# A decoder layer on one core: context and keys as fp16 pairs, the cross-attention tail moved to the key banks, and a new order of the second loop

## The edit

- The first loop gets a side job: each turn loads the next element's context, finds its largest magnitude (VectorE, then an all-reduce over partitions on GpSimd), takes a power of two from it, and stores the scaled context as an fp16 pair (high from ScalarE, low from VectorE) with two scale factors to `cx_dram`. The order of the first loop's steps is changed on every engine to take this in.
- The second loop loads that pair. `key_project` is three fp16 passes with the key weights as an fp16 pair; the scale is folded into the exponential. `context_transpose` transposes both halves in fp16. `key_out` still copies the transposed exponentials to `kext`; ScalarE then casts them to fp16 (`key_high`), GpSimd subtracts to get the low half (`key_low`), and `key_context` is three fp16 passes.
- The tail of the cross-attention (`attended`, `squares`, `row_norms`) uses the key banks `bk` in place of `bt`, and its second half runs one turn later; so the feed-forward's second half is two turns behind (`hb`). There is one more turn, and the order of the steps is new on every engine.

```diff
...
+C_UP = 2.0 ** 14
+K_UP = 14.0 * float(np.log(2.0))
+CXW = 2 * E + 4
...
+            def load_ctx(b):
+                if counts(b):
+                    sp.wait_ge(s_clo, b)
+                sp.sem_inc(s_passed_sp, 1)
+                sp.dma_start(cx[:, :], d["ctx"][bass.ds(b, 1), :, :].rearrange("o p e -> (o p) e")).then_inc(s_cx, 16)
+
+            def store_ctx(b):
+                sp.wait_ge(s_cdown, 2 * b + 2)
+                sp.sem_inc(s_passed_sp, 1)
+                sp.wait_ge(s_clo, b + 1)
+                sp.sem_inc(s_passed_sp, 1)
+                sp.dma_start(cx_dram[bass.ds(b, 1), :, :].rearrange("o p e -> (o p) e"), cx_all[:, :]).then_inc(s_cst, 16)
...
+            def ctx_all(b):
+                pool.wait_ge(s_cmax, b + 1)
+                pool.sem_inc(s_passed_pool, 1)
+                nc.gpsimd.partition_all_reduce(call[:, :], cmax[:, :], P, MAX).then_inc(s_call, 1)
...
+            def ctx_high(b):
+                if counts(16 * b):
+                    act.wait_ge(s_cst, 16 * b)
+                act.wait_ge(s_cup, b + 1)
+                nc.scalar.activation(cx_all[:, 0:E], cx[:, :], ACT.Identity, scale=cup[:, 0:1]).then_inc(s_chi, 1)
...
+            def ctx_max(b):
+                dve.wait_ge(s_cx, 16 * (b + 1))
+                nc.vector.tensor_reduce(cmax[:, :], cx[:, :], AX.X, ALU.max, apply_absolute_value=True).then_inc(s_cmax, 1)
+
+            def ctx_power(b):
+                dve.wait_ge(s_call, b + 1)
+                nc.vector.tensor_scalar(cpow[:, :].bitcast(I32), call[:, :].bitcast(I32), 0x7F800000, None,
+                                        ALU.bitwise_and).then_inc(s_cpow, 1)
+
+            def ctx_down(b):
+                if counts(16 * b):
+                    dve.wait_ge(s_cst, 16 * b)
+                dve.wait_ge(s_cpow, b + 1)
+                nc.vector.tensor_scalar(cdown, cpow[:, :], P_LEAST, 1.0 / C_UP, ALU.max, ALU.mult).then_inc(s_cdown, 1)
+
+            def ctx_up(b):
+                dve.wait_ge(s_cdown, 2 * b + 1)
+                nc.vector.tensor_scalar(kscale, cdown, shared["scale_k"][:, 0:1], None, ALU.mult).then_inc(s_cdown, 1)
+                nc.vector.reciprocal(cup[:, :], cdown).then_inc(s_cup, 1)
+
+            def ctx_low(b):
+                dve.wait_ge(s_chi, b + 1)
+                nc.vector.scalar_tensor_tensor(cx_all[:, E:2 * E], cx[:, :], cup[:, 0:1], cx_all[:, 0:E], ALU.mult,
+                                               ALU.subtract).then_inc(s_clo, 1)
+
             def ln2_statistics(g):
...
-            run(-1, True, False, False)
+            run(-1, True, True, False, False, False)
             if weights:
                 weights(0)
-            run(0, True, True, False)
+            run(0, True, True, True, False, False)
             if weights:
                 weights(1)
             if ready:
                 ready()
-            for i in range(1, 3):
-                run(i, True, True, True)
-            with eng.Fori(3, batches - 1) as i:
-                run(i, True, True, True)
-            run(batches - 1, False, True, True)
-            run(batches, False, False, True)
+            run(1, True, True, True, True, False)
+            run(2, True, True, True, True, True)
+            run(3, True, True, True, True, True)
+            with eng.Fori(4, batches - 2) as i:
+                run(i, True, True, True, True, True)
+            run(batches - 2, False, True, True, True, True)
+            run(batches - 1, False, False, True, True, True)
+            run(batches, False, False, False, True, True)
+            run(batches + 1, False, False, False, False, True)
+
+        def last_one(b):
+            return isinstance(b, int) and b == batches - 1
 
         def rows(ap, b):
             return ap[bass.ds(b, 1), :, :].rearrange("o p e -> (o p) e")
@@ -1053,10 +1169,12 @@
         @block.sync
         def _(sp):
             def load_ctx(kb):
-                if counts(4 * kb):
-                    sp.wait_ge(S["k_full"], 4 * kb)
+                if counts(kb):
+                    sp.wait_ge(S["kinv_ready"], kb)
+                    sp.sem_inc(S["passed_sp"], 1)
+                    sp.wait_ge(S["cxt_full"], 2 * kb)
                 sp.sem_inc(S["passed_sp"], 1)
-                sp.dma_start(cx[:, :], rows(d["ctx"], kb)).then_inc(S["cx_loaded"], 16)
+                sp.dma_start(cx_all[:, :], rows(cx_dram, kb)).then_inc(S["cx_loaded"], 16)
...
+            def key_low(b, s):
+                pool.wait_ge(S["kt_high"], 8 * b + s + 1)
+                if counts(8 * b + s + 1 - KRING):
+                    pool.wait_ge(S["a_full"], 8 * b + s + 1 - KRING)
+                r = s % KRING
+                nc.gpsimd.tensor_tensor(kxl[:, r, :], kext[:, r, :], kxh[:, r, :], ALU.subtract).then_inc(S["kt_low"], 1)
...
-                nc.scalar.activation(kexp[:, j, :], bk[:, :, :].rearrange("p a b -> p (a b)"), ACT.Exp, bias=kneg[:, j:j + 1],
-                                     accum_out=ksum[:, j:j + 1]).then_inc(S["k_exp"], 1)
+                nc.scalar.activation(kexp[:, j, :], bk[:, :, :].rearrange("p a b -> p (a b)"), ACT.Exp, bias=kbias[:, j:j + 1],
+                                     scale=kscale, accum_out=ksum[:, j:j + 1]).then_inc(S["k_exp"], 1)
...
                 act.wait_ge(S["kt_full"], 8 * b + s + 1)
                 if counts(8 * b + s + 1 - KRING):
+                    act.wait_ge(S["kt_low"], 8 * b + s + 1 - KRING)
+                nc.scalar.copy(kext[:, s % KRING, :], b_kt[:, :]).then_inc(S["kt_out"], 1)
+
+            def key_high(b, s):
+                act.wait_ge(S["kt_out"], 8 * b + s + 1)
+                if counts(8 * b + s + 1 - KRING):
                     act.wait_ge(S["a_full"], 8 * b + s + 1 - KRING)
-                nc.scalar.copy(kext[:, s % KRING, :], b_kt[:, :]).then_inc(S["kt_out"], 1)
+                nc.scalar.copy(kxh[:, s % KRING, :], kext[:, s % KRING, :]).then_inc(S["kt_high"], 1)
 
...
-                nc.scalar.copy(cxt[:, 4 * g:4 * g + 4, :].rearrange("p s c -> p (s c)"), b_kt[:, :]).then_inc(S["cxt_out"], 1)
+                nc.scalar.copy(cxt[:, g, :, :], b_kt16).then_inc(S["cxt_out"], 1)
...
-                nc.vector.tensor_reduce(kneg[:, j:j + 1], bk[:, :, :], AX.XY, ALU.max, negate=True).then_inc(S["k_max"], 1)
+                nc.vector.tensor_reduce(kneg[:, j:j + 1], bk[:, :, :], AX.XY, ALU.max, negate=True).then_inc(S["k_top"], 1)
+
+            def key_bias(b, j):
+                dve.wait_ge(S["k_top"], 4 * b + j + 1)
+                nc.vector.tensor_scalar(kbias[:, j:j + 1], kneg[:, j:j + 1], kscale, K_UP, ALU.mult, ALU.add).then_inc(S["k_max"], 1)
...
             def key_project(b, j):
                 if j == 0:
                     pe.wait_ge(S["cx_loaded"], 16 * (b + 1))
+                    if counts(2 * b - 2):
+                        pe.wait_ge(S["xt_ready"], 2 * b - 2)
                 if counts(4 * b + j):
                     pe.wait_ge(S["k_exp"], 4 * b + j)
+                cols = slice(j * P, (j + 1) * P)
                 for h in range(2):
-                    last = nc.tensor.matmul(bk[:, h, :], wk[:, j * P:(j + 1) * P], cx[:, h * BANK:(h + 1) * BANK],
-                                            start=True, stop=True)
+                    half = slice(h * BANK, (h + 1) * BANK)
+                    nc.tensor.matmul(bk[:, h, :], wk_hi[:, cols], cx_hi[:, half], start=True, stop=False)
+                    nc.tensor.matmul(bk[:, h, :], wk_lo[:, cols], cx_hi[:, half], start=False, stop=False)
+                    last = nc.tensor.matmul(bk[:, h, :], wk_hi[:, cols], cx_lo[:, half], start=False, stop=True)
                 last.then_inc(S["k_full"], 1)
 
-            def context_transpose(b, g, x):
+            def context_transpose(b, g):
                 if g == 0:
                     pe.wait_ge(S["cx_loaded"], 16 * (b + 1))
                 if g:
                     pe.wait_ge(S["cxt_out"], 2 * b + 1)
-                elif x:
-                    if counts(8 * b):
-                        pe.wait_ge(S["kt_out"], 8 * b)
-                for s in range(4 * g, 4 * g + 4):
-                    last = nc.tensor.transpose(b_kt[:, (s % 4) * P:(s % 4 + 1) * P], cx[:, s * P:(s + 1) * P], id32[:, :])
+                elif counts(8 * b):
+                    pe.wait_ge(S["kt_out"], 8 * b)
+                for s in range(NS):
+                    last = nc.tensor.transpose(b_kt16[:, s, :], (cx_hi, cx_lo)[g][:, s * P:(s + 1) * P], idh[:, :])
                 last.then_inc(S["cxt_full"], 1)
 
             def query_transpose(b, s):
-                if s == 0:
-                    if counts(2 * b):
-                        pe.wait_ge(S["xt_ready"], 2 * b)
                 if counts(8 * b + s):
                     pe.wait_ge(S["eq_out"], 8 * b + s)
                 pe.wait_ge(S["q_norm"], 8 * b + s + 1)
@@ -1638,8 +1821,6 @@
                 if s == 0:
                     pe.wait_ge(S["cxt_out"], 2 * b + 2)
                     pe.wait_ge(S["k_exp"], 4 * b + 4)
```

(208 more changed lines are left out.)

437 lines of the change are left out of this document (208 added, 229 removed).

## What the kernel has to compute

```python
def _L0_xattn_ref(q, k, v, Wq, Wk, Wv, Wo, bo, g):     # k = v = ctx
    qh = jnp.einsum('bcn,oc->bon', q, Wq).reshape(b, HEADS, DIM_HEAD, -1)
    kh = jnp.einsum('bcn,oc->bon', k, Wk).reshape(b, HEADS, DIM_HEAD, -1)
    vh = jnp.einsum('bcn,oc->bon', v, Wv).reshape(b, HEADS, DIM_HEAD, -1)
    qh = jax.nn.softmax(qh, axis=-2) * SCALE
    kh = jax.nn.softmax(kh, axis=-1)
    context = jnp.einsum('bhdn,bhen->bhde', kh, vh)
    out = jnp.einsum('bhde,bhdn->bhen', context, qh)
    out = out.reshape(b, HIDDEN, -1)
    out = jnp.einsum('bcn,oc->bon', out, Wo) + bo[None, :, None]
    norm = jnp.maximum(jnp.sqrt(jnp.sum(out * out, axis=1, keepdims=True)), 1e-12)
    return out / norm * g * np.sqrt(DIM)

x = x + attn(layernorm(x))
x = x + xattn(layernorm(x), ctx, ctx)
x = x + ffn(layernorm(x))
```

## Baseline

| what | value |
|---|---|
| median of 3 runs | 2822.94 us (2820.07 to 2823.62) |
| profiled execution | 2830.53 us, span 2828.4 us |
| granted clock of TensorE, mean | 0.983 |
| TensorE busy | 2611.0 us, 92% of the span |
| VectorE busy | 2009.0 us, 71% |
| ScalarE busy | 1684.8 us, 60% |
| GpSimd busy | 1104.8 us, 39% |
| first loop, TensorE busy in 400 to 500 us | 99.54 us |
| second loop, TensorE busy in 2000 to 2100 us | 95.51 us |

### Profiler output for the unedited kernel

How to read it: one execution, slowest core, us unless ns; L and a number is a source line. 1 busy time by engine, 2 the same in 40 slices (tenths; PEclk the granted TensorE clock), 3 DMA queues, 4 the chain that set the end, 5 groups by cost and what they waited for, 6 DMA issues and landing times.

```text
span 2828.4 us, 50158 instructions
## 1 busy us (share of the span) xinstructions
PE 2611.0 (92%) x15249; PEld 1457.6 (52%) x15312; DVE 2009.0 (71%) x3905; ACT 1684.8 (60%) x4214; POOL 1104.8 (39%) x907
## 2 busy tenths in 40 slices
PE   0999999999999999967999999999999999999994
PEld 0455555555555555533555555555555555555552
DVE  6766666666666666633878787878777777778784
ACT  1656555555556665534676666666666666675753
POOL 0334434444444444421434353434343434444442
PEclk9999999999999999988999999999999999999997
DMA  4011111111111111114011010101011111111110
GB/s 173 31 53 59 59 59 59 59 59 52 52 51 59 59 59 59 49 64 160 35 48 53 36 59 30 59 30 59 35 54 37 52 37 52 37 52 37 52 45 15
DMA packets 45028, 155.04 MB, mean 55 GB/s; under 512 B 5312, under 2 KB 6592, under 8 KB 44992
## 3 DMA queue, kind: packets, MB, share of 16 engines
q1 hardware_dynamic: 44992, 154.59, 14.8%
HBM read 104.24 MB, written 50.33 MB: 55 GB/s over the span
## 4 chain that ended last, share of the span: by engine, by line
PE 39%; DMA 4%; issue 4%; POOL 4%; DVE 2%; ACT 1%; SPq 0%; POOLq 0%; DVEq 0%; ACTq 0%
PE bt L1697 7%; PE bk L1610 7%; PE ba L1657 5%; DMA cx<-ctx 4%; PE bt L1647 4%; PE bt L1634 3%; PE bt L1704 2%; POOL rnorm L1122 2%; PE ba L1679 2%; PE bu L1679 2%; PE bq L1602 2%; PE bq L1600 2%; PE bq L1601 2%; PE bt L1728 1%; POOL xs L1116 1%
## 5 line engine op out<-in xcount | busy, mean ns | idle before, releaser
L409 POOL TENSOR_TENSOR prob<-prob,rsum 128x512 f32<-128x512 f32 x256 | 277.1, 1095 | 657.3 <-DVE rsum L580 657.3
L462 ACT ACTIVATE prob<-prob,negmax 128x128 f32<-128x128 f32 x1024 | 396.2, 390 | 34.3 <-DVE negmax L576 33.2
L1105 POOL TENSOR_TENSOR qe<-qe,qinv 128x512 f32<-128x512 f32 x256 | 266.6, 1044 | 257.3 <-DVE qinv L1363 256.8
L1369 DVE TENSOR_REDUCE kneg<-bk 128x1 f32<-128x1024 f32 x128 | 156.1, 1219 | 225.4 <-PE bk L1610 225.4
L1179 ACT COPY kext<-bt 128x512 f32<-128x512 f32 x256 | 147.8, 577 | 202.3 <-PE bt L1647 199.3
L1122 POOL TENSOR_TENSOR rnorm<-ssq,x_minus_half 128x8 f32<-128x8 f32 x32 | 52.8, 1649 | 537.6 <-DVE ssq L1470 537.6
L470 ACT COPY probt<-scores 128x512 f32<-128x512 f32 x256 | 144.5, 591 | 194.2 <-PE scores L830 194.2
L1657 PE MATMUL ba<-kext,cxt 128*128 128x512 f32 x512 | 257.5, 595 | 0.0
L1610 PE MATMUL bk<-cx,x_wk 128*128 128x512 f32 x512 | 248.5, 608 | 8.0 <-ACT kexp L1172 8.0
L1697 PE MATMUL bt<-qet,gm 128*128 128x512 f32 x512 | 233.7, 599 | 0.0
L1184 ACT ACTIVATE qe<-qe,x_scale_q 128x512 f32<-128x512 f32 x256 | 182.2, 724 | 68.4 <-DVE qe L1352 64.4
(11 more groups left out here) (187 smaller groups left out, 6060.8 us busy)
## 6 DMA issues: line engine op xcount, KB each, us to landing
xa<-x SPq DMA_DIRECT2D x32, 512.0 KB, 3.7
xres<-x SPq DMA_DIRECT2D x32, 512.0 KB, 4.7
x_dram<-x SPq DMA_DIRECT2D x32, 512.0 KB, 2.9
xn_dram<-xn_all SPq DMA_DIRECT2D x32, 512.0 KB, 2.6
x_xn<-xn_dram SPq DMA_DIRECT2D x32, 512.0 KB, 3.2
cx<-ctx SPq DMA_DIRECT2D x32, 512.0 KB, 5.0
x_res<-x_dram SPq DMA_DIRECT2D x32, 512.0 KB, 5.7
out<-y SPq DMA_DIRECT2D x32, 512.0 KB, 2.6
```

Source lines behind the costliest of these rows:

```text
L409: nc.gpsimd.tensor_tensor(prob[:, k], prob[:, k], rsum[:, k].unsqueeze(2).to_broadcast([P, NG, P]), ALU.mult).then_inc(s_norm, 1)
L462: last = nc.scalar.activation(prob[:, k, g, :], prob[:, k, g, :], ACT.Exp, bias=negmax[:, k, g:g + 1], accum_out=psums[:, k, g:g + 1])
L1105: nc.gpsimd.tensor_tensor(e, e, qinv[:, r, :].unsqueeze(2).to_broadcast([P, XH, XD]), ALU.mult).then_inc(S["q_norm"], 1)
```

## A guess before measuring

The prediction took TensorE, busy 96.4 of 100 us, to bound the second loop. It summed 2823 - 106 (fp16 matmuls) - 18 (idle time) + 10 (pipeline) + 3 (context split) = 2712 us, 8 in 10 between 2650 and 2790 us.

## On the chip

The edit cost 16.0% of the run time.

The changed kernel takes 3271.64 us (3271.42 to 3280.08) beside 2821.51 us before: 1.160 times as long, 95% interval 1.158 to 1.162. The profiled execution took 3271.46 us, span 3269.3 us, mean granted clock 0.915.

The account below looks back on a forecast made before the run.

Parts of the forecast that it names:

- 0 to 5 us for splitting the context in the first loop: First loop: context splitting beside a TensorE 99% busy adds 0 to 5 us in all, entered as +3 us.
- VectorE's 3 us and ScalarE's 1 us a turn: First loop: splitting the context adds about 3 us of VectorE and 1 us of ScalarE work a turn.
- 106 + 18 us gained in the second loop: Second loop, TensorE: fp16 passes save about 106 us in 32 turns; the new order regains 18 us of idle time.
- the 3.3 foreseen: Second loop, key projection and key-context product: from 6.9 to 5.2 us each, saving 3.3 to 3.4 us a turn.
- the 3.9 us a turn that was forecast: Second loop, TensorE: 3.3 to 3.4 us a turn from fp16 passes, plus a third of 1.7 us idle time.
- The rival that was named: Second loop: if the key-bank chain lasts 48.5 us, the turn grows 1.8 us, time near 2885 us; chance of slower 0.10.
- The 10 us for the longer pipeline: Second loop's longer pipeline: one added partial turn costs an estimated 10 us.
- the 111 that were forecast: Whole kernel: the forecast net gain, from 2823 us down to 2712 us.

## Review

### Why the prediction was wrong

**The main cause.** The changed kernel is 450 us slower, and 399 us of this come from one GpSimd instruction a turn, the all-reduce that finds the context's largest magnitude. Its record shows 0.38 us, but it holds GpSimd 13.5 us a turn (13.2 to 14.0): 5.7 to 6.3 us ahead of it and 6.8 to 7.7 us behind it, in which GpSimd changes to the all-reduce and back to elementwise work. It stands between the first and the second normalisation of the softmax, which TensorE waits for, and the turn of the first loop grew from 35.65 to 47.79 us. Replaced by an elementwise instruction, it gave back the 399 us (3271.6 to 2872.2 us). Added alone to the old kernel at that place, unread, it made 3224.6 us of 2820. Put at the end of GpSimd's turn, where that engine stood idle 18.5 us, it cost nothing (2821.8 beside 2819.7 us). What GpSimd does during the change has no record and stays open.

**The step that failed first: 0 to 5 us for splitting the context in the first loop.** The prediction counted VectorE's 3 us and ScalarE's 1 us a turn, found room for both, and gave the GpSimd instruction no price at all. The two times that it named were right (measured 3.2 us on VectorE, 1.2 us on ScalarE), but even these were not nearly free: with the all-reduce replaced, that loop's turn is 36.29 us, 0.6 us above before, and its start is 18 us longer, together 38 us in place of 0 to 5. Why was not separated. The trace of the kernel before already had a hint of the missing one, in its setup, where an all-reduce is followed by elementwise work:

```profile
58.37 1.84 POOL L153 PARTITION_ALL_REDUCE wmax_all<-wmax  x1 [32.20 <-DVE wmax L194]
61.56 0.10 POOL L393 MEMSET minus_half<- 128x1 f32 x1 [1.34 <-POOLq L104]
69.91 0.59 POOL L424 TENSOR_TENSOR rstd<-moments,minus_half 128x1 f32<-128x1 f32 x1 [8.25 <-issue]
```

8.25 us of "issue" stand ahead of the first elementwise instruction that follows a change of kind, once per execution. The changed kernel makes such a change, and the one in the other direction, in every turn. The Trainium skill says of it, under "Instruction dispatch" in "GPSIMD Engine Reference", that the first call to a freshly loaded GpSimd kernel additionally pays a code load of about 6 us, with no profile instruction to show it. The traces agree in size for the way in (5.7 to 6.3 us in every turn of the loop); the way back, 6.8 to 7.7 us, they show on top of that.

**The second failed step: 106 + 18 us gained in the second loop.** The prediction priced cheaper fp16 matmuls at 106 us and idle time won back by the new order at 18 us. Measured: no clear gain (a turn of 46.36 us, beside 46.17 to 46.47 us in four traces of the old second loop). The price of the matmuls was right: an fp16 pass follows its neighbour after 0.22 us, and the two key products fell from 13.9 to 11.0 us a turn, counted from start to start over 22 turns with the wait below out of the way; 3.0 us of the 3.3 foreseen. What failed is the idle time: the new order made a new wait. The new order puts the last query projection of one element shortly ahead of the first of the next, both on one buffer of normalised rows, and the reload of that buffer stood in the load queue behind a context load that waits for VectorE. TensorE waited 2.1 us a turn for it, and in some turns the matmuls behind it ran at the lower clock level. With the two loads swapped the turn fell to 44.30 us, and the kernel became 67 us faster. So of the 3.9 us a turn that was forecast (3.3 of matmuls, 0.6 of idle time), 1.9 to 2.2 are real.

**What became of the rest there.** With the loads swapped TensorE is busy 96.2 of 100 us, no more than before (96.4), and its idle time is 1.8 us a turn in both traces: the new order won back none of it, it only has other waits (for the key exponential 0.7 us a turn, 15.4 us in 23). About 1 us of the 3.0 was lost in other products. Half of it is in the last product of the feed-forward (`down`): its records take 452 ns in the mean, beside 378 before, because about a third of them ran at the lower clock level (634 in place of 379 ns). The other half was not separated, and why the clock falls there was not tested.

**The rival that was named** was a long chain through the key banks in the second loop, with 2885 us. It did not come about: the second loop's turn did not grow, and the longest of TensorE's waits on the key banks was 0.8 us (0.6 us a turn). The loss lay in the other loop. The 10 us for the longer pipeline were about right: with both faults out, the passage between the loops and the tail are 9 us longer.

**The clock.** In the first loop the granted clock fell from 1.00 to 0.88. This is a consequence: with the all-reduce replaced it is 1.00 again in that loop. After the 11.5 us of waiting in two pieces the matmuls start 0.42 us apart for some 4 us, which adds about 2 us to each turn.

**With both faults out** (the all-reduce replaced and the two loads swapped) the kernel takes 2810.9 us, 0.35% less than before (0.22 to 0.48%): in the profiled executions the fp16 pairs and the new order together are worth 58 to 68 us in the second loop (46.17 to 46.47 us a turn before, 44.29 after). The split's other work (0.4 us a turn, 13 us), a longer start (20 us), passage (7 us) and tail (2 us) take some 42 us of that back. By the medians, without the two faults the change gains 9 us of the 111 that were forecast, and this run leaves out the maximum over partitions.

### What to carry to other kernels

A small operation of another kind on GpSimd is priced by what stands around its record, not by the record: look at the start of the next instruction, and count the change over and back (here 13.5 us) once for each time that the kinds alternate in a loop. Such an operation belongs where its engine is idle anyway, or several of them in a row. When a new order brings the last use and the first refill of a single buffer close together, check what stands ahead of that refill in the load queue.

### What was not expected of the hardware

- A GpSimd all-reduce between elementwise instructions holds the engine 13.2 to 14.0 us for 0.38 us of record, in this kernel's first loop; a second one right behind it starts 0.30 us later, and in the turn read the two together held it 14.4 us (5.85 + 0.72 + 7.82).
- Where nothing waits on it, that hold cost no time: 2821.8 beside 2819.7 us, with a turn of 35.65 us in both.
- VectorE's conversion of 128x1024 rows to bf16 took 1522 ns in the median of the changed second loop (811 at the least) and 811 ns in every turn before, with GpSimd busy 60 us in 100 in place of 44. This was read from two traces; the cause was not tested.
